# One mixing block read ahead of its last slot tile, constants in another order, attention's bias as a matmul

**Trace summary.** How to read it: one execution, slowest core, us unless ns; L and a number is a source line. 1 busy time by engine, 2 the same in 40 slices (tenths; PEclk the granted TensorE clock), 3 DMA queues, 4 the chain that set the end, 5 groups by cost and what they waited for, 6 DMA issues and landing times.

```text
span 1403.8 us, 20956 instructions; the slowest of 8 cores (1393.9 to 1403.8 us)
## 1 busy us (share of the span) xinstructions
PE 1221.2 (87%) x6065; PEld 502.5 (36%) x6065; DVE 629.2 (45%) x1377; ACT 739.5 (53%) x1257; POOL 385.9 (27%) x440
## 2 busy tenths in 40 slices
PE   3999999999978877899959977899888669999994
PEld 1333333333322222444424432334333334444442
DVE  0434334343565675640000426889987776000131
ACT  3578887776766766434300313667676644431110
POOL 4000000000061334310072323546566540263010
PEclk8999999999998997899979998999999879999998
DMA  9510000007053534870076794502317454284020
GB/s 154 103 16 15 16 16 1 1 1 120 1 150 83 138 103 117 157 186 16 0 122 118 142 232 85 111 16 61 91 71 152 139 118 124 75 152 88 1 90 30
DMA packets 44013, 119.91 MB, mean 85 GB/s; under 512 B 20481, under 2 KB 20865, under 8 KB 38144
## 3 DMA queue, kind: packets, MB, share of 16 engines
q0 software_dynamic: 16272, 78.65, 29.2%
q1 hardware_dynamic: 27632, 39.92, 9.2%
HBM read 137.43 MB, written 31.46 MB: 120 GB/s over the span
## 4 chain that ended last, share of the span: by engine, by line
PE 64%; DVE 11%; issue 10%; ACT 6%; DMA 4%; POOL 3%; SPq 1%; DVEq 0%; ACTq 0%; POOLq 0%
PE SL L1206 11%; PE CX L433 8%; PE SL L1212 8%; PE P L393 5%; PE SL L409 5%; PE P L1212 4%; PE CX L1212 4%; PE P L387 3%; PE P L511 3%; PE SL L1536 3%; PE P L1206 2%; PE CX L1206 2%; DVE XS L758 2%; PE CX L511 1%; DMA CB<-cbits 1%
## 5 line engine op out<-in xcount | busy, mean ns | idle before, releaser
L1206 PE MATMUL SL<-XT,W 128*128 128x512 bf16 x768 | 174.0, 384 | 0.0
L639 ACT ACTIVATE PB<-SL,BSP 128x512 bf16<-128x512 f32 (+1 forms) x240 | 133.1, 620 | 53.0 <-PE SL L409 37.5
L642 ACT ACTIVATE PB<-SL 128x1024 bf16<-128x1024 f32 x140 | 138.6, 1016 | 38.9 <-PE SL L409 37.1
L393 PE MATMUL P<-XB,WQK 128*128 128x512 bf16 x512 | 141.1, 387 | 14.1 <-DMA XB<-xT 14.1
L409 PE MATMUL SL<-QK 64*128 64x512 bf16 (+3 forms) x640 | 117.0, 361 | 29.4 <-ACT PB L639 13.7
L1212 PE MATMUL SL<-W,H 128*128 128x512 bf16 x512 | 116.3, 386 | 16.2 <-DMA W<-W2g 14.8
L1267 ACT ACTIVATE H<-SL,CP 128x512 bf16<-128x512 f32 x96 | 66.0, 688 | 100.9 <-PE SL L1206 99.9
L1347 DVE SCALAR_TENSOR_TENSOR XE<-SL,STATS,XE 128x512 f32<-128x512 f32 x16 | 11.7, 750 | 226.7 <-PE SL L1212 226.7
L1206 PEld LDWEIGHTS SL<-XT,W 128*128 128x128 bf16 x768 | 75.1, 99 | 89.4 <-issue 5.0
L433 PE MATMUL CX<-PB,VTHI 128*128 128x512 bf16 (+3 forms) x320 | 90.9, 368 | 10.4 <-DVE PB L990 6.7
L958 DVE CAST QK<-P 128x512 bf16<-128x512 f32 x64 | 44.2, 690 | 111.6 <-PE P L393 111.4
(11 more groups left out here) (225 smaller groups left out, 2074.2 us busy)
## 6 DMA issues: line engine op xcount, KB each, us to landing
W<-W1g POOLq DMA_DIRECT2D x16, 1024.0 KB, 18.6
W<-W2g POOLq DMA_DIRECT2D x16, 1024.0 KB, 10.4
XS<-x SPq DMA_DIRECT2D x16, 512.0 KB, 5.3
X<-XS SPq DMA_DIRECT2D x16, 512.0 KB, 3.0
XS<-X SPq DMA_DIRECT2D x16, 512.0 KB, 3.8
y<-XS SPq DMA_DIRECT2D x16, 512.0 KB, 3.2
WQK<-Wqkh POOLq DMA_DIRECT2D x8, 512.0 KB, 5.2
X2B<-XS POOLq DMA_DIRECT2D x16, 256.0 KB, 6.0
```

The costliest lines, as they stand in the source:

```text
L393: mm = e.matmul(out, k.WQK[:, w0:w0 + 128], k.XB[b][c], start=(c == 0), stop=(c == NC - 1))
L639: ac = e.activation(pb[:, i * 512 + lo:(i + 1) * 512], sl[:, i * 512 + lo:(i + 1) * 512], AF.Exp, scale=0.125, bias=k.BSP[:, b:b + 1])
L642: ac = e.activation(pb, sl, AF.Exp, scale=0.125)
L1206: mm = e.matmul(P[up_bank(l, i)], w[:, q + c * 128:q + c * 128 + 128], k.XTS[l][b][:, c * 512:c * 512 + 512], start=(c == 0), stop=(c == N ...
```

**Starting point.**

- time, median of 3 runs (lowest to highest): 1401.73 us (1401.38 to 1403.55)
- profiled execution: its time, and its span on core 0: 1405.36 us, 1403.8 us
- spans of the 8 cores: 1393.9 to 1403.8 us
- busy: PE, DVE, ACT, POOL: 87%, 45%, 53%, 27% of the span
- chain that ended last: PE 64%, DVE 11%, issue 10%, ACT 6%, DMA 4%, POOL 3%
- 0 to 40 us: PE 17.38 us busy, DMA share 0.98
- 40 to 380 us (attention): PE 324.48 us, ACT 263.85 us, DVE 141.30 us busy
- 400 to 563 us (output projection in the loop): PE 125.97 us, DVE 107.67 us, POOL 63.24 us busy, clock 0.90
- 832 to 870 us (into the mixing): PE 18.15 us, DVE 20.50 us, ACT 12.10 us busy, clock 0.78
- 24 matmuls 128x512 of the output projection in a row, from 568.21 us: 5.20 us
- VTA and RTA, four loads of 1024 KB issued 777.8 to 779.6 us: the last landed 26.4 us after its issue
- scatters X2B<-XE, x8: median 18.4 us from issue to landing

**Computes.**

```python
x = layernorm(x + attention(x) @ Wo + bo)        # 16 heads of 64, causal, ALiBi
top = the 1024 rows with the highest x @ w_router
x[top] += sigmoid(score) * (gelu(x[top] @ W1 + b1) @ W2 + b2)
x = layernorm(x)   # of both parts of the layer before: x + its output
# layer 1: mixing of each row with the row before it, then k, v, r projections
xx = x shifted down by one row (zero first)
k, v, sr = (x*mk + xx*(1-mk)) @ Wk.T, (... mv ...) @ Wv.T, sigmoid((... mr ...) @ Wr.T)
x = layernorm(x + (sr * wkv(k, v)) @ Wo1)        # wkv: a scan along the rows
x = layernorm(x + (ffn(x) for the selected rows, x for the others))
```

**Patch.** The constants that the first steps need (EV, BSP and the triangle mask TRI, now cut out of CB) are loaded first; CP, the rest of CB and the bias follow behind XB of block 2, and what VectorE makes of them is made at step 40 of the attention. The bias `bo` becomes three bf16 pieces in three partitions, added to each output half by a matmul with K=3; GpSimd's additions go. In the boundary to the mixing, zeros are written into the X2B rows of slot tile 7, block 0 is transposed without tile 7, and tile 7 is placed into it by a matmul of its normalised rows (Y7) with a one-hot (OH7) onto the transposed block, copied back by ScalarE. Tile 7's own rows go to X2B after block 0 was read, behind the second halves of the mixing weights, which were moved there. XTM and some buffers have other addresses.

```diff
     s = k.s
-    e.dma_start(out=k.EV, in_=k.evd).then_inc(s.ev_in, 16)
-    e.dma_start(out=k.CP, in_=k.cpack).then_inc(s.cp_in, 16)
-    e.wait_ge(s.xb0b_in, 16)
-    e.dma_start(out=k.BSP, in_=k.bspd).then_inc(s.bsp_in, 16)
-    e.dma_start(out=k.BITS, in_=k.cbits).then_inc(s.cb_in, 16)
+    e.dma_start(out=k.EV, in_=k.evd).then_inc(s.first_in, 16)
+    e.dma_start(out=k.BSP, in_=k.bspd).then_inc(s.first_in, 16)
+    e.dma_start(out=k.TRI, in_=k.cbits[:, 640:768]).then_inc(s.first_in, 16)
+    e.wait_ge(s.xb2_in, 16)
+    e.dma_start(out=k.CP, in_=k.cpack).then_inc(s.rest_in, 16)
+    e.dma_start(out=k.BITS[:, 0:640], in_=k.cbits[:, 0:640]).then_inc(s.rest_in, 16)
+    e.dma_start(out=k.BITS[:, 768:960], in_=k.cbits[:, 768:960]).then_inc(s.rest_in, 16)
+    e.dma_start(out=k.BOF, in_=k.bod.to_broadcast([3, D])).then_inc(s.rest_in, 16)
...
 
+    def constants():
+        e.wait_ge(s.rest_in, 64)
+        k.v(e.tensor_copy(k.ATT[:, :, 0:2], k.IDP))
+        k.v(e.memset(k.CB_, 0.0))
+        e.tensor_copy(k.IDB, k.IDN)
+        e.tensor_scalar(k.IDM, k.IDN, -1.0, None, ALU.mult).then_inc(s.idb_set, 1)
+        for q in range(2):
+            t = k.v(e.tensor_copy(k.BOP, k.BOF))
+            e.wait_ge(s.v_tick, t)
+            t = k.v(e.scalar_tensor_tensor(k.BOF, k.BOP, k.CP[0:3, 178 + q:179 + q], k.BOF, ALU.mult, ALU.add))
+            e.wait_ge(s.v_tick, t)
+        e.tensor_copy(k.BO3, k.BOF).then_inc(s.bo_set, 1)
+
     def take_out(m):
...
         evicted = FILLED[n] // 8
+        if n == STEPS:
...
+    if l == 0 and part != 1:
+        if kk == 0:
+            e.wait_ge(s.bo_set, 1)
+        e.matmul(k.P[wo_bank(l, kk)], k.ONES[0:3, :], k.BO3[:, h * 512:h * 512 + 512], start=True, stop=False)
     for c in range(4 if part == 1 else 0, 4 if part == 0 else NC):
         if l == 0:
...
     b, times = xs_no(l, i)
     x = k.XS[l][b][:, h * 512:h * 512 + 512]
-    if h == 0 and l == 0:
-        e.wait_ge(s.xs_b, i + 1)
-    elif h == 0:
+    if h == 0:
         e.wait_ge(s[f"xs{b}_in"], 16 * times)
...
-    e.wait_ge(s.wr_in, 32)
-    for i in range(8):
-        row_bias(e, k, i)
     for i in range(12):
-        if i in BIAS_BEFORE:
-            row_bias(e, k, BIAS_BEFORE[i])
         tile(i)
...
+        t = k.v(e.tensor_scalar(k.VK, k.IDF[:, 7:8], -256.0, None, ALU.add))
+        e.wait_ge(s.v_tick, t)
+        t = k.v(e.tensor_scalar(k.OH7, k.IOTA, k.VK, None, ALU.is_equal))
+        e.wait_ge(s.v_tick, t)
...
         e.wait_ge(s.y_r, 8 * l + j + 1)
+        if l == 0 and j == 7:
+            e.wait_ge(s.zs_out, 16)
+            e.tensor_scalar(k.Y7, x, k.MM[:, j:j + 1], k.RP[:, j, 0:1], ALU.subtract, ALU.mult).then_inc(s.y7_set, 1)
         e.tensor_scalar(x, x, k.MM[:, j:j + 1], k.RP[:, j, 0:1], ALU.subtract, ALU.mult).then_inc(s.yn, 1)
...
     if l == 0:
-        e.wait_ge(s.d_mm, 8)
-        load_half(e, k.VTA, k.vtd, 0, s.vtl_in)
-        load_half(e, k.RTA, k.rtd, 0, s.rtl_in)
-        load_half(e, k.VTA, k.vtd, 1, s.vth_in)
-        load_half(e, k.RTA, k.rtd, 1, s.rth_in)
+        t = k.g(e.memset(k.Y7, 0.0))
+        e.wait_ge(s.g_tick, t)
+        e.indirect_dma_start(out=k.X2B, out_offset=bass.IndirectOffsetOnAxis(ap=k.IDI[:, 7:8], axis=0),
+                             in_=k.Y7, in_offset=None).then_inc(s.zs_out, 16)
+        spread_slots(e, k)
+        return
...
-            e.indirect_dma_start(out=k.X2B, out_offset=to, in_=x, in_offset=None).then_inc(s[f"so{j}_out"], 16)
-            e.indirect_dma_start(out=k.X2, out_offset=to, in_=x, in_offset=None).then_inc(s[f"sx{j}_out"], 16)
...
-            for i in range(3):
-                e.wait_ge(s[f"so{i}_out"], 16)
-                e.wait_ge(s[f"sx{i}_out"], 16)
-            load_half(e, k.KTA, k.ktd, 0, s.ktl_in)
-        if l == 0 and j == 5:
-            e.wait_ge(s.so3_out, 16)
-            e.wait_ge(s.sx3_out, 16)
-            load_half(e, k.KTA, k.ktd, 1, s.kth_in)
-    if l == 0:
-        e.wait_ge(s.d_mm, 16)
-        e.memset(k.XTM[:, :, 15:16], 0.0).then_inc(s.z_set, 1)
...
+def spread_slots(e, k):
...
+    def to(j):
+        return bass.IndirectOffsetOnAxis(ap=k.IDI[:, j:j + 1], axis=0)
+
+    def low(j, src):
+        e.indirect_dma_start(out=k.X2B, out_offset=to(j), in_=src, in_offset=None).then_inc(s[f"so{j}_out"], 16)
+
+    def full(j):
+        e.indirect_dma_start(out=k.X2, out_offset=to(j), in_=k.XE[0][j],
+                             in_offset=None).then_inc(s[f"sx{j}_out" if j < 5 else "sxl_out"], 16)
+
+    e.wait_ge(s.d_mm, 8)
+    load_half(e, k.VTA, k.vtd, 0, s.vtl_in)
+    load_half(e, k.RTA, k.rtd, 0, s.rtl_in)
+    for j in range(4):
+        e.wait_ge(s.yn, j + 1)
+        low(j, k.XE[0][j])
+        full(j)
+    for i in range(3):
+        e.wait_ge(s[f"so{i}_out"], 16)
+        e.wait_ge(s[f"sx{i}_out"], 16)
+    load_half(e, k.KTA, k.ktd, 0, s.ktl_in)
+    e.wait_ge(s.yn, 5)
+    low(4, k.XE[0][4])
+    full(4)
+    e.wait_ge(s.yn, 6)
+    low(5, k.XE[0][5])
+    e.wait_ge(s.yn, 7)
+    low(6, k.XE[0][6])
+    full(5)
+    full(6)
+    e.wait_ge(s.so4_out, 16)
+    e.wait_ge(s.sx4_out, 16)
+    e.memset(k.XTM[:, :, 15:16], 0.0).then_inc(s.z_set, 1)
+    e.wait_ge(s.yn, 8)
+    full(7)
+    load_half(e, k.VTA, k.vtd, 1, s.vth_in)
+    load_half(e, k.RTA, k.rtd, 1, s.rth_in)
+    e.wait_ge(s.so3_out, 16)
+    e.wait_ge(s.sx3_out, 16)
+    load_half(e, k.KTA, k.ktd, 1, s.kth_in)
+    e.wait_ge(s.xtb0_in, 64)
+    e.wait_ge(s.xtb1_in, 64)
...
 
+    def merge(c):
+        if c % 4 == 0:
+            e.wait_ge(s.xtb0_in if c < 4 else s.xtb1_in, 64)
+        if c == 0:
+            e.wait_ge(s.y7_set, 1)
+        if c >= 2:
+            e.wait_ge(s.fix_cp, c - 1)
+        out = P[6 + c % 2]
+        e.matmul(out, k.IDB, k.XTM[:, c, 16:528], start=True, stop=False)
+        e.matmul(out, k.Y7[:, 128 * c:128 * c + 128], k.OH7, start=False, stop=True).then_inc(s.fix_mm, 1)
+
     def difference(i):
         blk, c = i // NC, i % NC
-        if c % 4 == 0:
+        if blk == 0:
+            e.wait_ge(s.fix_cp, c + 1)
+        elif c % 4 == 0:
             e.wait_ge(s.xtb0_in if c < 4 else s.xtb1_in, 64 * (blk + 1))
         if i == 0:
             e.wait_ge(s.z_set, 1)
-        if 4 <= i < 10:
-            e.wait_ge(s.lerp_p, i - 3)
+        if 2 <= i < 10:
...
             count(e, k, 1, 2 * p)
             count(e, k, 1, 2 * p + 1)
 
-    for i in range(4):
-        difference(i)
+    merge(0)
+    merge(1)
+    difference(0)
+    merge(2)
+    difference(1)
+    merge(3)
     for ws in w_low:
         e.wait_ge(ws, 16)
 
...
+        if kc + 2 < NC:
+            difference(kc + 2)
+        if 1 <= kc < 5:
+            merge(kc + 3)
...
 
+    def merged(c):
+        e.wait_ge(s.fix_mm, c + 1)
+        e.activation(k.XTM[:, c, 16:528], P[6 + c % 2], AF.Identity).then_inc(s.fix_cp, 1)
+
+    for i in range(4):
+        merged(i)
     for i in range(NC):
         product(i)
-    for j in range(8):
-        e.wait_ge(s[f"sx{j}_out"], 16)
+        if 1 <= i < 5:
+            merged(i + 3)
+    slots_back(e, k)
...
     e.dma_start(out=k.WRB, in_=k.wrd[1].to_broadcast([128, D])).then_inc(s.wr_in, 16)
-    for j in range(8):
+    for j in range(7):
         e.wait_ge(s[f"so{j}_out"], 16)
+    e.wait_ge(s.zs_out, 16)
+    e.wait_ge(s.sx4_out, 16)
 
...
     turned(0, 1)
+    e.wait_ge(s.so7_out, 16)
     turned(1, 0)
     turned(1, 1)
-    for j in range(8):
-        e.wait_ge(s[f"sx{j}_out"], 16)
+    slots_back(e, k)
...
```

More of the change, by code:

```diff
@@ L37 @@
 SEMAPHORES = (
-    "z_set cp_in cb_in ev_in bsp_in xs_b wr_in "
+    "z_set first_in rest_in bo_set wr_in "
     "xb0a_in xb0b_in xb1_in xb2_in xb3_in wv0_in wv1_in wqk0_in wqk1_in "
@@ L177, in allocate @@
         self.OH = [at(f"OH{i}", o, 512, BF16) for i, o in enumerate((30208, 31232, 18432, 19456))]
-        self.BO = at("BO", 32256, D)
+        self.BO3 = at("BO3", 32256, D, BF16, 3)
+        self.BOF = at("BOF", 12288, D, F32, 3)
+        self.BOP = at("BOP", 16384, D, BF16, 3)
         self.B2 = at("B2", 20480, D)
@@ L198, in allocate @@
         wat = ((69248, 56896, 102016, 110208, 118400, 126592, 93824, 77440),
-               (60992, 69184, 77376, 118336, 85568, 134976, 143168, 93760))
+               (60992, 69184, 77376, 151360, 85568, 134976, 143168, 93760))
         self.W = [[at(f"W{l}{g}", o, 4096, BF16) for g, o in enumerate(wat[l])] for l in range(2)]
         h0 = [at(f"H0{l}", o, FC * 512, BF16) for l, o in enumerate((179840, 180064))]
-        h1 = (((36416, 20), (85632, 8), (175744, 4)), ((101952, 16), (151360, 16)))
+        h1 = (((36416, 20), (85632, 8), (175744, 4)), ((101952, 16), (118336, 8), (159552, 8)))
         self.HB = []
@@ L211, in allocate @@
             (36416, 40512, 44608, 48704, 52800, 134784, 138880, 65088))],
-                   [at(f"XS1{i}", o, D) for i, o in enumerate((32256, 175968, 151360, 126784))]]
+                   [at(f"XS1{i}", o, D) for i, o in enumerate((32256, 175968, 118336, 126784))]]
```

(85 more changed lines are left out.)

**Estimate beforehand.** The prediction priced PE's waits and work on the chain at the start, output projection and mixing: -7 +3 -2.35 +3 +2, about -1.5 us, taken as -2.5 with less GpSimd work. Predicted 1399.2 us, range 1391 to 1407.

**Effect.** The kernel now needs 2.5% more time.

| | before | after |
|---|---|---|
| time, median (lowest undisturbed to highest undisturbed) | 1402.64 us (1401.38 to 1403.55) | 1436.91 us (1436.55 to 1437.08) |
| ratio to before, 95% interval | 1 | 1.0247 (1.0223 to 1.0270), about 34.6 us longer |
| profiled execution: time, span | 1405.36, 1403.8 us | 1436.74, 1435.2 us (core 2) |

The kernel became slower by 2.5%, where 1399.2 us was forecast. The medians are over four runs of each kernel, and one run of each, in which a die was slowed, is left out of the ranges and of the ratio.

The account below looks back on a forecast made before the run.

Parts of the forecast that it names:

- The start: At the start, loading BSP and the mask first removes nearly all of PE's waits of 6.74 and 0.84 us: about -7 us.
- Three microseconds given back by the constants: At attention step 40, VectorE makes constants and bias pieces ahead of a mask that PE wants: +3 us charged.
- The estimate of 5 us for VectorE's stretch: At step 40, constants and three bias pieces take VectorE about 5 us in one stretch, estimated from similar operations.
- The bias by TensorE: At the output projection, 32 added matmuls take 6.9 us of PE; partly bound by others, so +3 us charged.
- GpSimd's first addition: At the output projection, GpSimd's first bias addition, 2.35 us on the chain, goes: -2.35 us.
- The mixing: At the mixing, block 1's transposes end at about 877 instead of 875.07 us: +2 us charged.
- reading ahead wins little: At the mixing, transposes wait behind the WRB load, starting at about 838 instead of 842.04 us; little gained.
- TensorE would be served about 7 us after the first transpose was issued: At the mixing, transposes start at about 838 us and PE is served at about 845, against 849.05 before.
- the strongest way to the other side: Late weight loads delay block 1 by 8 us, full 6.9 us of bias matmuls on chain: about 1409 us; no chance given.
- The merge and its pace: At the mixing, merge, ScalarE's copy and the two-bank pace cost about 3 us of the earlier serving of PE.
- The sum: Whole kernel: -7 +3 -2.35 +3 +2, about -1.5 us.
- less work on GpSimd: Less work on GpSimd may help VectorE by a little, taking the sum from about -1.5 to -2.5 us.

**Why the prediction was wrong.**

The prediction said 1399.2 us; 1436.9 us was measured, ratio 1.0247. Point by point:

**The start, forecast 7 us gained: right.** Loading ScalarE's biases and the mask first cut a wait of 6.74 us to 1.34 us and removed one of 0.84 us. In a kernel with the old boundary, the new start and bias, and VectorE's constants cut into six parts, the projections of queries, keys and values ended 7.3 us earlier (381.7 for 389.05 us, medians of the cores).

**Three microseconds given back by the constants: too small.** The estimate of 5 us for VectorE's stretch was right (5.3 us measured), the charge of 3 us was not: TensorE stood 5.08 us of it, and the granted clock from 100 to 150 us was 0.93, where it was 1.00 with the stretch split over six steps without masks. The split alone let the projections end 6.5 us earlier and made the kernel 7 us faster (ratio to before 0.9913 for 0.9962).

**The bias by TensorE, forecast +3 us, less 2.35 us of GpSimd's first addition: about right.** In the kernel with split constants the stretch from the last projection to the first matmul of the feed-forward network took as long as before within 1 us (187.0 for 186.5 us by medians). The 32 added matmuls were offset; no run separates what offset them.

**The mixing, forecast +2 us: this step failed.** It was right that block 0's transposes stand behind the load of WRB in SyncE's list and that reading ahead wins little: they were issued at 826.06 us, 0.83 us behind that load, where it was 5.57 us before, and in the kernels with the weight loads at their old place TensorE was served 2.5 to 3.5 us sooner after the network than before. The step that failed is that TensorE would be served about 7 us after the first transpose was issued (845 for a start at 838). It was served 35.65 us after. The late weight loads running against the transposes were named only as the strongest way to the other side, with 8 us and for block 1; they hit block 0. **The main cause of the slower kernel is this: three 1 MB loads issued beside the transposes.** From 836 to 860 us the queue of the transposes moved 718 packets and the loads 409, and in the next 4 us 3176 packets. With the three loads alone put back to their old place, ahead of the end of the network, the ratio fell from 1.0247 to 1.0088, about 22 us, and the idle time of TensorE on the slowest core from 41.20 to 15.20 us. The Trainium skill, page "DMA: Bandwidth & Descriptors", section "Queues, rings and completion order", says that each DMA engine goes round the queues it has work for, one packet from each in turn. The trace agrees roughly and not exactly: 1.8 packets of the transposes went for one of the loads, where strict turns would give one for one. In bytes the loads took 2.96 MB for 0.17, since one of their packets held about 7 KB (2.96 MB by 409) and one of the transposes' about 0.24 KB (0.17 MB by 718).

**The merge and its pace, forecast about 3 us: 17 us measured.** The merge is the matmul that places tile 7 into a chunk of block 0. From the first matmul on XTM to VectorE's first scan it took 31.7 us for 14.3. The prediction put one price on merge, copy and pace, with no row under it, while the order of each engine's list made rings of waits. ScalarE's next product stood behind the copy of a later merge, and TensorE issued that merge only behind a wait for GpSimd's sum; and with two PSUM banks for four, a difference could be only two chunks ahead. Issuing all merges and copies ahead of the first projections gave 5 to 7 us of the stretch (27.0 us), forming the differences four chunks ahead in four banks 7 more (20.2 us). The last 5.9 us lie where the engines merge and copy ahead of the first mixes. With the loads back, the merges ahead and four banks the kernel took 0.9981 of before (0.9971 to 0.9992); with the old boundary and the other parts of the change it took 0.9962 (0.9948 to 0.9976): placing the tile paid nothing.

**The sum.** The terms add up to -1.35 us, which the prediction rounds to -1.5. Start, constants and bias together were worth 5.3 us (ratio 0.9962), where the forecast's own terms for them make 3.35; the boundary cost the difference to 1.0247, 2.85% or about 40 us, where 2 us were charged. The repaired boundary (0.9981) stands 0.2% or 2.7 us behind the old one (0.9962), and its two stretches, 15.4 and 20.2 us, are 2.5 us longer than the old boundary's 18.8 and 14.3. The further 1 us forecast for less work on GpSimd is priced by no run.

**What to carry to other kernels.**

Before bulk loads are moved, ask what small-packet transfer is in flight in the same microseconds, not only what stands behind them in their own queue: here the transposes moved 30 packets a microsecond beside the loads (718 in 24 us) and 794 behind them (3176 in 4 us). When work is put into a pipeline of several engines, write down each engine's order and follow one item round: a ring of waits sets the pace, and no sum of durations shows it. Once-only work of an engine that is half idle belongs in small parts where nobody waits for that engine.

**What the runs showed of the hardware.**

The low granted clock outlasts the pause. In the 41 us pause the clock fell to the lower of its two levels (1.2 of 2.4 GHz), TensorE's first matmuls behind it, from 861.71 us, still ran at 0.51, and the next 5 us show 1.00. Busy times of after (window us, PE, PEld for weight loads, DVE, ACT, POOL, granted clock, DMA share, GB/s):

```profile
855.00:860.00 5.00, 0.00 (x0) 0.00 (x0) 0.00 (x0) 0.00 (x0) 0.00 (x0) 0.50 1.07 162
860.00:865.00 5.00, 3.19 (x8) 0.96 (x9) 0.21 (x1) 1.19 (x2) 0.00 (x0) 0.51 0.71 153
865.00:870.00 5.00, 2.87 (x14) 0.96 (x13) 2.51 (x4) 2.46 (x4) 3.28 (x3) 1.00 0.16 57
```

VectorE was slower beside GpSimd's additions. Groups by shape of VectorE from 400 to 563 us, before and then after (line engine op names shapes xcount | busy us, mean ns | idle before):

```profile
L758 DVE SCALAR_TENSOR_TENSOR XS<-P,XS 128x512 f32<-128x512 f32 x23 | 15.8, 689 | 21.0 <-PE P L511 20.9
...
L972 DVE TENSOR_TENSOR CTX<-CXS,REC 64x512 bf16<-64x512 f32 x14 | 14.4, 1031 | 10.1 <-ACT REC L627 9.9
L990 DVE TENSOR_TENSOR PB<-PB,CB 128x256 bf16<-128x256 bf16 x24 | 13.3, 568 | 7.1 <-ACT PB L642 3.6 <-ACT PB L644 3.5
```
```profile
L758 DVE SCALAR_TENSOR_TENSOR XS<-P,XS 128x512 f32<-128x512 f32 x22 | 15.2, 690 | 27.2 <-PE P L519 27.1
...
L985 DVE TENSOR_TENSOR CTX<-CXS,REC 64x512 bf16<-64x512 f32 x14 | 10.4, 742 | 11.4 <-ACT REC L635 11.2
L999 DVE TENSOR_TENSOR PB<-PB,CB 128x256 bf16<-128x256 bf16 x24 | 6.8, 295 | 6.5 <-ACT PB L650 3.6 <-ACT PB L652 2.7 <-issue 0.2
```

The same 24 masks took 568 ns each before and 295 after, the 14 normalisations 1031 and 742 ns; the additions that read one operand from PSUM did not change (689 and 690 ns). The Trainium skill, page "GPSIMD Engine Reference", section "1. Specifications", says that GpSimd shares its SBUF interfaces with VectorE and contends with instructions that have two SBUF inputs. The rows agree with it: both kinds that became faster read two operands from SBUF. The trace of before agrees too: from 60 to 390 us, ahead of the additions, its masks took 285 ns and its normalisations 684 ns. No run took the additions away alone, so this reading rests on these traces.
